# Block 0 with another order of loads and splits, a few constants made on the chip, and one spare tile fewer at the end

**Profile.** One profiled execution on the slowest core, in us unless ns is written; L12 is line 12 of the kernel. 1 busy time (PEld: TensorE's weight loads), 2 busy tenths in 40 slices (PEclk: granted clock), 3 DMA queues, 4 the chain that ended last, 5 costly groups with the idle time before them and its releaser, 6 DMA issues. The chain is left out here.

```text
span 976.2 us, 16253 instructions
## 1 busy us (share of the span) xinstructions
PE 950.0 (97%) x4922; PEld 786.4 (81%) x4923; DVE 808.7 (83%) x1423; ACT 714.1 (73%) x951; POOL 428.8 (44%) x446
## 2 busy tenths in 40 slices
PE   5999999999999999999999999999999999999995
PEld 4887787878787878787878787878787878999995
DVE  4898989897989898989898988898989898667663
ACT  3778787777777777777777777777777777554552
POOL 5992305252515151515151525252424235577754
PEclk9999999999999999999999999999999999999998
DMA  9997998999999989898989898989999997123320
GB/s 349 361 333 293 362 361 335 350 350 354 336 361 343 369 331 371 336 367 336 366 336 367 334 362 332 369 340 371 377 410 366 359 316 260 34 70 107 85 76 21
DMA packets 61703, 299.02 MB, mean 306 GB/s; under 512 B 9161, under 2 KB 19788, under 8 KB 28896
## 3 DMA queue, kind: packets, MB, share of 16 engines
q1 hardware_dynamic: 56880, 289.21, 79.2%
q0 software_dynamic: 4352, 8.53, 2.4%
q10 hardware_dynamic: 432, 0.79, 0.2%
HBM read 289.37 MB, written 9.65 MB: 306 GB/s over the span
## 5 line engine op out<-in xcount | busy, mean ns | idle before, releaser
L516 DVE TENSOR_TENSOR lo<-raw,hi 128x1024 fp32r<-128x1024 f32 x512 | 611.1, 1222 | 65.4 <-ACT hi L368 48.5
L368 ACT CAST hi<-raw 128x1024 fp32r<-128x1024 f32 x512 | 533.2, 1054 | 154.4 <-PE ps L988 136.6
L986 PE MATMUL ps<-hi,zh 128*128 128x512 f32 x1024 | 408.2, 399 | 7.9 <-DVE zl L544 5.3
L988 PE MATMUL ps<-hi,zl 128*128 128x512 f32 x1024 | 400.3, 391 | 0.0
L987 PE MATMUL ps<-lo,zh 128*128 128x512 f32 x1024 | 399.2, 390 | 0.0
L986 PEld LDWEIGHTS ps<-hi,zh 128*128 128x128 f32 x1024 | 192.6, 188 | 63.3 <-DVE lo L516 15.5
L988 PEld LDWEIGHTS ps<-hi,zl 128*128 128x128 f32 x1024 | 192.5, 188 | 41.8
L987 PEld LDWEIGHTS ps<-lo,zh 128*128 128x128 f32 x1024 | 192.9, 188 | 37.9
L909 POOL TENSOR_TENSOR ms<-st 128x4 f32<-128x4 f32 x32 | 41.2, 1288 | 315.1 <-DVE st L523 315.1
L934 POOL DMA_INDIRECT buckets<-rows,slot x64 | 70.2, 1098 | 165.2 <-DVE slot L663 139.1
L925 POOL TENSOR_TENSOR ex<-cst,df 128x32 f32<-128x32 f32 x16 | 99.7, 6230 | 11.1 <-DVE df L630 11.1
(11 more groups left out here) (107 smaller groups left out, 712.7 us busy)
## 6 DMA issues: line engine op xcount, KB each, us to landing
raw<-in_adj SPq DMA_DIRECT2D x256, 1024.0 KB, 5.7
xg<-in_x SPq DMA_DIRECT2D x32, 256.0 KB, 5.3
u<-buckets SPq DMA_DIRECT2D x72, 66.0 KB
hid<-in_xt SPq DMA_DIRECT2D x13, 256.0 KB, 4.7
u<-in_wd SPq DMA_DIRECT2D x4, 512.0 KB, 7.7
out<-o,ids POOLq DMA_INDIRECT x72, 2.3
buckets<-rows,slot POOLq DMA_INDIRECT x64
hid<-in_xt ACTq DMA_DIRECT2D x3, 256.0 KB, 4.5
```

What stands on the lines that cost most here:

```text
L368: act.copy(hi[:, j % HL, :], raw[:, c % RAW, h, :]).then_inc(hi_done, 1)
L516: nc.vector.tensor_tensor(lo[:, j % HL, :], raw[:, c % RAW, h, :], hi[:, j % HL, :].bitcast(F32), ALU.subtract).then_inc(lo_done, 1)
L986: nc.tensor.matmul(dst, ah, bh, start=start, stop=False)
L988: return nc.tensor.matmul(dst, al, bh, start=False, stop=stop)
```

**Old kernel.**

- time, median of 3: 978.38 us
- the profiled execution: its time, its span: 978.44 us, 976.2 us
- PE busy: 950.0 us, 97% of the span
- DVE, ACT, POOL busy: 83%, 73%, 44% of the span
- mean clock granted to TensorE: 0.995 of full speed
- busy of the 5 us from 5, 10 and 15 us: PE: 3.97, 2.76, 1.89 us
- granted clock from 15 to 20 us, from 20 to 25 us: 0.77, 0.89
- 80 to 90 us: PE busy: 9.15 of 10 us
- cast `hi`, 128x1024: mean: 1054 ns
- low split `lo`, 128x1024: mean: 1222 ns
- longest waits of PE in the first 100 us: 5.5 us for the constants; 5.3 us for `zl`; 0.9 us for `lo`

**Computes.**

```python
def reference(x, adj, weight, bias, W1, b1, Wg, bg, Wd, bd):
    ...
    # graph layer: A = adj, features = layernorm(x)
    agg_feats = jnp.matmul(A, features)
    cat_feats = jnp.concatenate([features, agg_feats], axis=-1)
    out = jnp.einsum('nd,df->nf', cat_feats, weight)
    ...
    x = x + relu(out + bias)
    # mixture of experts on layernorm(x): the one best of 8 experts for each row
    H = gelu(xf @ W1 + b1)
    probs = softmax(H @ Wg + bg)
    assign = argmax(probs)
    for e in range(8):
        y = H @ Wd[e] + bd[e]
        out = out + where(assign == e, probs[:, e:e + 1] * y, 0.0)
    x = x + out
```

**Modification.**

- Loads: the x tiles 0 and 1, chunk 0 in two loads of half a chunk, and the transposed x tiles are issued from one queue (only the first transposed tile from ACT's) in another order; the table of constants comes after chunk 2.
- The ones for the column sums and four small constants of the layernorm are written by GpSimd instead of being read from the table.
- TensorE runs 6 and 4 products of zeros around the product of the column sums.
- In block 0, `hi` of a chunk comes ahead of `z_hi` on ACT, and `z_lo(c)` comes after `lo(c)` on DVE (before, `z_lo(c + 1)` did); the x statistics run 2 instead of 4 tiles ahead.
- The split of W1 and three casts of constants move from block 0 into block 1.
- Stage 2: the last of the 72 tiles gets no expert product, no combination and no store; a tile's store waits for that tile instead of for the pair; the copy of the row numbers and the wait for the old store move from `combine` to `with_bias`.

```diff
             sp.dma_start(w12s[:], w12).then_inc(w12_in, 16)
+            load_x(0, 0)
+            load_x(1, 1)
+            first_rows = adj[0:P, :].rearrange("p (h n) -> p h n", h=HC)
+            sp.dma_start(raw[:, 0, 0, :], first_rows[:, 0, :]).then_inc(half_in, 16)
+            load_xt(1)
+            sp.dma_start(raw[:, 0, 1, :], first_rows[:, 1, :]).then_inc(raw_in[0], 16)
+            load_chunk(0, 1)
+            load_x(2, 2)
+            load_xt(2)
+            load_chunk(0, 2)
+            load_x(3, 3)
             sp.dma_start(cst[:], consts).then_inc(cst_in, 16)
-            load_x(0, 0)
-            for c in range(NC):
-                load_chunk(0, c)
-                if 1 <= c + 1 < XS:
-                    load_x(c + 1, c + 1)
-                if c == 0:
-                    sp.dma_start(gbc[:], gnn_b).then_inc(gb_in, 16)
+            sp.dma_start(gbc[:], gnn_b).then_inc(gb_in, 16)
+            for c in range(2, NC):
+                if c > 2:
+                    load_chunk(0, c)
...
-                g = c + XS
-                if g < NC:
+                g = c + 2
+                if XS <= g < NC:
...
-            for g in range(XT):
-                act.dma_start(xts[:, g, :], xt[g * P:(g + 1) * P, :]).then_inc(xt_in[g], 16)
+            act.dma_start(xts[:, 0, :], xt[0:P, :]).then_inc(xt_in[0], 16)
             split_hi(0, 0, [0])
             z_hi(0)
             split_hi(0, 0, [1])
             u_copy(0)
-            for c in range(1, NC):
+            split_hi(0, 1, [0])
+            z_hi(1)
+            split_hi(0, 1, [1])
+            u_copy(1)
+            for c in range(2, NC):
+                split_hi(0, c)
                 z_hi(c)
-                split_hi(0, c)
                 u_copy(c)
-            act.wait_ge(w1_in, 16)
-            act.copy(w1h[:], w1raw).then_inc(w1h_done, 1)
...
+            start_stats(0)
             dve.wait_ge(wsum_done, 1)
             nc.vector.scalar_tensor_tensor(out=w12s[:], in0=ps[:, TB, 0:2 * D], scalar=-1.0 / D, in1=w12s[:],
                                            op0=ALU.mult, op1=ALU.add).then_inc(wc_done, 1)
-            start_stats(0)
             start_stats(1)
-            nc.vector.tensor_copy(tri[:], cst[:, C_TRI:C_TRI + P])
...
-            start_stats(2)
             split_lo(0, 0, [0])
             z_lo(0)
             split_lo(0, 0, [1])
+            start_stats(2)
+            split_lo(0, 1, [0])
+            z_lo(1)
+            split_lo(0, 1, [1])
             start_stats(3)
-            for c in range(NC):
-                if c >= 1:
-                    split_lo(0, c)
-                if c + 1 < NC:
-                    z_lo(c + 1)
-                if c + 4 < NC:
-                    start_stats(c + 4)
+            for c in range(2, NC):
+                split_lo(0, c)
+                z_lo(c)
+                if c + 2 < NC:
+                    start_stats(c + 2)
...
+            def run_up(n):
+                for _ in range(n):
+                    nc.tensor.matmul(ps[:, GB, 0:P], padrows[:, 0:P], padrows[:, 0:P], start=True, stop=True)
...
-            pe.wait_ge(cst_in, 16)
+            pe.wait_ge(zeros_done, 1)
+            run_up(FIRST_UP)
+            pe.wait_ge(ones_done, 1)
             pe.wait_ge(w12_in, 16)
-            nc.tensor.matmul(ps[:, TB, 0:2 * D], cst[:, C_ONE:C_ONE + P], w12s[:], start=True, stop=True).then_inc(wsum_done, 1)
+            nc.tensor.matmul(ps[:, TB, 0:2 * D], onesf, w12s[:], start=True, stop=True).then_inc(wsum_done, 1)
+            run_up(THEN_UP)
             pe.wait_ge(wc_done, 1)
             z_and_u(0)
             z_and_u(1)
...
-            def store(r, k):
-                pool.wait_ge(cst_in, 16)
-                pool.wait_ge(o_done[k], r)
-                for t in range(2):
+            def store(r, k, tiles=2):
+                for t in range(tiles):
+                    pool.wait_ge(cst_in, 16)
+                    pool.wait_ge((o_first, o_done)[t][k], r)
                     nc.gpsimd.indirect_dma_start(
...
+                store(ROUNDS, k, 1 if k == RING - 1 else 2)
```

More of the change, by code:

```diff
@@ L37 @@
 NB = N // BN
+FIRST_UP, THEN_UP = 6, 4
 KH = HID // P
@@ L52 @@
 PAIRS = MAXT // 2
+MOST = (N - E) // P + E
+assert MOST == MAXT - 1
 EPS = 1e-5
@@ L66 @@
 C_BASE = C_IOTA + E
-C_HALF = C_BASE + E + 1
-C_E = C_HALF + BT
+C_E = C_BASE + E + 1
 C_P = C_E + BT * E
@@ L72 @@
 C_UPTO = C_ROW0 + P
[L73 to L76, removed]
+C_LEN = C_UPTO + E * E
 def bass_gnn_moe_kernel(nc, x, xt, adj, w12, gnn_b, w1, b1, wg, bg, wd, bd, consts, tokens, out):
@@ L140, in bass_gnn_moe_kernel @@
         padrows = sb("padrows", [P, ROW], F32, one)
+        lnc = sb("lnc", [P, 4, BT], F32, one)
+        onesf = rows[:, 1, 0, 0:P]
         w12s = sb("w12s", [P, 2 * D], F32, one)
@@ L196, in bass_gnn_moe_kernel @@
         w1h_done, w1l_done, pad_done = sem("w1h_done"), sem("w1l_done"), sem("pad_done")
+        zeros_done, ones_done, lnc_done, half_in = sem("zeros_done"), sem("ones_done"), sem("lnc_done"), sem("half_in")
         hi_done, lo_done, part_done = sem("hi_done"), sem("lo_done"), sem("part_done")
@@ L216, in bass_gnn_moe_kernel @@
         h2_done, gelu2_done = sem("h2_done"), sem("gelu2_done")
-        y_done, base_done, out_done = sem("y_done"), sem("base_done"), sem("out_done")
+        y_done, base_done = sem("y_done"), sem("base_done")
+        o_first = [sem(f"o_first{s}") for s in range(RING)]
         o_done = [sem(f"o_done{s}") for s in range(RING)]
@@ L227, in h2_bank, with before_last @@
             return H2B[(2 * k + h // 2) % 3]
+        def before_last(r, k):
+            return o_done[(k - 2) % RING], r + (k - 2) // RING + 1
         def t2_bank(i):
@@ L361, in split_hi @@
             def split_hi(b, c, hs=range(HC)):
-                act.wait_ge(raw_in[c % RAW], (b * (NC // RAW) + c // RAW + 1) * 16)
+                if isinstance(b, int) and b == 0 and c == 0 and hs == [0]:
+                    act.wait_ge(half_in, 16)
+                else:
+                    act.wait_ge(raw_in[c % RAW], (b * (NC // RAW) + c // RAW + 1) * 16)
                 for h in hs:
@@ L446, in body @@
                         gate_copy(b - 2)
+                    if not gated and c == 8:
+                        act.wait_ge(w1_in, 16)
+                        act.copy(w1h[:], w1raw).then_inc(w1h_done, 1)
                     split_hi(b, c)
@@ L552, in _ @@
                                            op0=ALU.mult, op1=ALU.add).then_inc(wc_done, 1)
-            start_stats(0)
             start_stats(1)
-            nc.vector.tensor_copy(tri[:], cst[:, C_TRI:C_TRI + P])
-            nc.vector.tensor_copy(ones[:], cst[:, C_ONE:C_ONE + P])
-            nc.vector.tensor_copy(run[:], cst[:, C_BASE:C_BASE + E + 1])
-            start_stats(2)
             split_lo(0, 0, [0])
@@ L561, in _, with first_of_hidden @@
             split_lo(0, 0, [1])
+            start_stats(2)
+            split_lo(0, 1, [0])
+            z_lo(1)
+            split_lo(0, 1, [1])
             start_stats(3)
-            for c in range(NC):
-                if c >= 1:
-                    split_lo(0, c)
-                if c + 1 < NC:
-                    z_lo(c + 1)
-                if c + 4 < NC:
-                    start_stats(c + 4)
-            dve.wait_ge(w1h_done, 1)
-            nc.vector.tensor_tensor(w1l[:], w1raw, w1h[:].bitcast(F32), ALU.subtract).then_inc(w1l_done, 1)
+            for c in range(2, NC):
[3 more added lines that the diff above has]
+                    start_stats(c + 2)
+            def first_of_hidden():
+                dve.wait_ge(cst_in, 16)
+                nc.vector.tensor_copy(tri[:], cst[:, C_TRI:C_TRI + P])
+                nc.vector.tensor_copy(ones[:], cst[:, C_ONE:C_ONE + P])
+                nc.vector.tensor_copy(run[:], cst[:, C_BASE:C_BASE + E + 1])
+                dve.wait_ge(w1h_done, 1)
+                nc.vector.tensor_tensor(w1l[:], w1raw, w1h[:].bitcast(F32), ALU.subtract).then_inc(w1l_done, 1)
             def residual(q, s, bank=TB):
@@ L670, in body @@
                         route(b - 2, s, c)
+                    elif c == 10:
+                        first_of_hidden()
                     split_lo(b, c)
@@ L778, in experts_of, with with_bias @@
                 return es
-            def with_bias(i, k, es):
+            def with_bias(i, r, k, es, reused, tiles=2):
                 if not (isinstance(i, int) and i < 2):
-                    dve.wait_ge(out_done, i - 1)
-                for t in range(2):
+                    dve.wait_ge(*before_last(r, k))
+                if reused is not None:
+                    dve.wait_ge(stored[k], reused)
+                nc.vector.tensor_copy(ids[:, k, :], rows2[:, k, :, D + 3].bitcast(U32))
+                for t in range(tiles):
                     last = nc.vector.scalar_tensor_tensor(out=half2[:, k % 2, t, :], in0=bdb[:, bass.ds(es[t], D)],
@@ L788, in with_bias, with combine @@
                 last.then_inc(base_done, 1)
```

(70 more changed lines are left out.)

**Forecast.** TensorE was taken to bound nearly the whole kernel. Block 0 gains 7.5 - 4.6 + 0.9 - 1.6 = 2.2 us and the end 1.6, so 978.4 - 2.2 - 1.6 = 974.6 us, range 971.0 to 977.6.

**After the run.** Change in run time: -0.2%.

The changed kernel takes 977.07 us (median of 20 runs), the kernel before 979.30 us in runs beside it (20 runs); the ratio is 0.998, 95% interval 0.9973 to 0.9986. So it is faster by about 2 us, where 3.8 us were forecast. The span of the profiled execution fell from 976.2 to 974.0 us.

What follows compares the result with a forecast made beforehand.

Steps and rivals of the forecast that it cites:

- block 0, for which 2.2 us were forecast: Block 0: earlier start, slower loop, less waiting at its end and late tiles together gain 2.2 us.
- The first product near 11 us: Start of block 0: first adjacency product near 11 us instead of 18.11, worth about 7.5 us by chunk 2.
- 1.6 us for late tiles: Block 0: an allowance of 1.6 us lost to tiles that land late.
- The new chain takes 4.9 us for a chunk: Loop of block 0: a chunk takes 4.9 us instead of 4.61, some 0.35 us over 13 chunks, costing 4.6 us.
- the way to a slower time: Block 0: loop takes 5.2 us, giving back 8 us, late x tiles cost 2 more, ending near 979.5; chance of slower 0.05.
- About 0.9 us of waiting at the turn to block 1 goes: Turn to block 1: moving the W1 split out and the last low splits ahead of z saves about 0.9 us.
- The end saves 1.6 us: End of the kernel: one GpSimd store fewer and an earlier first one save about 1.6 us.
- The full clock: Start of block 0: first product runs at full clock, as TensorE no longer rests 5.34 us before it; within the 7.5 us.

**Why the forecast of 974.6 us was too low.**

The main cause of the outcome: in block 0 the new order makes a circle of ACT and DVE that takes 5.02 us for a chunk, where a chunk took 4.53 us before, and that gives back all of the earlier start (`u_copy`, ACT's copy of u, waits for DVE's low part of z, `zl`; a cast stands behind `u_copy`, the two low splits wait for the casts, and the next `zl` stands behind them). Block 1 starts at 90.10 us, before the change at 89.90 us. With the changed block 0 and the old stage 2 the kernel took 979.10 us beside 978.99 us for the kernel before (ratio 1.0002). So block 0, for which 2.2 us were forecast, gained nothing, and the 2 us that were measured come from stage 2, at the end of the kernel.

- *The first product near 11 us, at the full clock, worth 7.5 us at chunk 2 less 1.6 us for late tiles.* Right: 10.98 instead of 18.11 us, products 0.23 us apart, and 6.66 us of lead at chunk 2, 0.8 more than the 5.9 summed; the 1.6 us were an allowance, read from no row. That lead hangs little on the first product: in the traces of four variants of the changed kernel it came at 11.68 to 12.53 us, and chunk 2 at 21.82 to 22.06 all the same.
- *The new chain takes 4.9 us for a chunk and costs 0.35 us over 13 chunks, 4.6 us.* The mechanism was right but for one link, and the term was mis-sized. The chain was named link by link: `u_copy`, both casts, one low split, `zl`, and `u_copy` again, since it waits for `zl`. Measured were 5.02 us, between the 4.9 forecast and the 5.2 named as the way to a slower time. The chain runs through one cast and both low splits (0.48 + 1.08 + 2.28 + 1.15 = 4.99), not both casts and one split. And the old pace was 4.53 us from chunk 2 to chunk 14 ((83.06 - 28.66) / 12), not the 4.61 of the one chunk that was read: chunks took 4.5 and 4.6 us in turn. From chunk 2 to chunk 14 the changed kernel took 60.24 us (22.00 to 82.24) instead of 54.40, so twelve chunks cost 5.84 us.
- *About 0.9 us of waiting at the turn to block 1 goes.* This step failed. The wait for the low split (0.85 us, ahead of chunk 15) did go, but chunk 15 is bound by the same circle: it needs no new z products on TensorE, so before it followed chunk 14 after 3.97 us (83.06 to 87.03), and now after 4.99 (82.24 to 87.23), with a wait of 1.98 us for `zl`. Instead of 0.9 us gained, 1.02 us were lost. Together 5.84 + 1.02 = 6.86 us were given back, 3.7 had been forecast (4.6 - 0.9); that is the miss.
- *The end saves 1.6 us, by one store fewer and an earlier first one.* Right: the traces show 1.28 for the store that is gone and 0.34 for the earlier first one; no run took these two apart. Some 0.5 us more lie ahead of the stores in the trace, and also in that of the kernel with the new block 0 and the old stage 2. They show as a shorter wait of TensorE near 887 us (1.53 us before, 0.89 and 0.75 in these two); the timed ratios don't resolve them, and their cause stays open.
- *The full clock, since TensorE no longer rests 5.34 us ahead of the first product.* The pace came as forecast: 0.23 us from product to product, where it was 0.43 before, at a granted clock of 0.77. The 10 products of zeros that the change adds at the start had no part in the time. Without them the products of chunk 0 were 0.23 us apart too, a chunk 0 that started 1.55 us later had caught up by chunk 2, and the kernel took 977.14 us (977.07 with them).

That the circle is the cause was shown from two sides. With one cast moved ahead of `u_copy`, into the 1.5 us in which ACT waited for `zl`, and nothing else changed, a chunk took 4.46 us from chunk 5 on, block 1 started at 83.24 us and the kernel took 969.36 us. With z ahead of the splits again from chunk 3 on, a chunk took 4.56 us, block 1 started at 85.65 us and the kernel took 972.39 us. The orders of the loads and of the row scales, which might have paced block 0 too, were unchanged in the first of these.

**What to carry to other kernels.**

A lead at the start is kept only while the engine that had the lead sets the pace; add up every circle of waits in the new order for one turn of the loop, and compare it with the old pace taken over many turns, also for the last turns, where the bounding engine has less to do. In an engine's queue the step that waits for another engine (here `u_copy` for `zl`) should have work in front of it that fills the wait: one cast moved was worth more than three times what the whole change had gained (7.7 against 2.2 us). But a step moved up can bring a wait of its own: early in the block the moved cast waited 2.70 us for one late load while `u_copy` stood behind it. At the end of a kernel, count the stores that follow one another after the last product: here each took 1.28 us, and one fewer took about that off the end.

**What the runs showed of the hardware.**

The granted clock in the profile's rows didn't show the slow z products of the first microseconds. In the kernel before, the 16 z products from 7.25 us on took 5.51 us, 0.34 each; in the changed kernel less its products of zeros 6.26 / 16 = 0.39 each; with them 1.99 / 8 = 0.25. The granted clock of the stretch from 5 to 10 us reads 1.00, the level of 2.4 GHz, in all three kernels:

```profile
5.00:10.00 5.00, 4.25 (x11) 2.93 (x10) 2.37 (x10) 1.05 (x1) 3.47 (x14) 1.00 0.87 311
```

That is the kernel without the products of zeros; the columns are the window and its length, busy us and count of PE, PEld, DVE, ACT and POOL, the clock, the DMA share and GB/s. The Trainium skill (TensorE: Matmul & The Clock Gate, What's actually happening) says that "the default state is throttled, and activity releases the throttle". The pace of the z products, faster after products of zeros, agrees with it; the clock column does not show it, and no run here shows that the clock is what slowed them.
